# Another order of the work after the attention, and three small operations moved or joined, in a one-core transformer sandwich

## The diff under test

Four things. The scheduler still takes the event that can begin first, but among equals now the one with the longest remaining chain of planned spans and lags (`to_end`), corrected by a constant per group of events (`URGENT`); ranks no longer count, except -1 for what the hand-written order holds. Many planned spans get other values. The mixer's norms lose h_centre and h_norm on VectorE; ScalarE applies them with two activations, and for that VectorE gives the negative mean and GpSimd its product with the inverse deviation. The offsets go from VectorE to GpSimd. The bias is held as a high and a low part in two rows of fp32r and added by one product. The waits for the turned tiles are for each of four tiles and no longer for the last one alone, as the order of tiles is free.

```diff
-                bout = sb(mx, "bout", [P, D])
-                first_row = sb(mx, "first_row", [P, P])
+                bout = sb(mx, "bout", [P, D], F32R)
+                one_rows = sb(mx, "one_rows", [P, P], F32R)
...
-            put("DVE", 0.28, "h_centre", ch, n, k, after=(("h_stats", ch, n, k),), rank=0)
-            put("DVE", 0.6, "h_norm", ch, n, k, after=(("h_rstd", ch, n, k), ("h_centre", ch, n, k)), rank=0)
+            put("ACT", 0.65, "h_norm", ch, n, k, after=(("h_rstd", ch, n, k),), rank=0)
...
-                    put("DVE", 0.45, "cos_scan", ch, n, k, after=[("cos_in", ch, n, k)] + before, rank=0)
+                    put("DVE", 0.7, "cos_scan", ch, n, k, after=[("cos_in", ch, n, k)] + before, rank=0)
...
-        put("DVE", 0.9, "p_sq", after=(("chan_in",), ("full", 1, 0, 1)), rank=3)
+        put("DVE", 2.8, "p_sq", after=(("chan_in",), ("full", 1, 0, 1)), rank=3)
...
-        put("DVE", 1.0, "scales", after=(("side_lo", 2), ("p_sq",), ("full", 1, 0, 8)), rank=3)
+        put("ACT", 1.0, "bout_hi", after=(("mixer_in",),), rank=1)
+        put("DVE", 0.75, "bout_lo", after=(("bout_hi",),), rank=1)
+        put("DVE", 3.2, "scales", after=(("side_lo", 2), ("p_sq",), ("full", 1, 0, 8)), rank=3)
...
-        put("DVE", 0.5, "offsets", 0, after=[("y_rstd", 2, tau) for tau in range(TB)], rank=1)
+        put("POOL", 1.2, "offsets", 0, after=[("y_rstd", 2, tau) for tau in range(TB)], rank=1)
...
+        URGENT = {('boundary', 0, 0): 9, ('boundary', 1, 0): 387, ('boundary', 1, 1): -19, ('boundary', 2, 0): 48, ('boundary', 2, 1): 43, ('boundary', 3, 0): -31,
+                  ('boundary', 3, 1): -139, ('dequant', 0, 0): -9, ('evict', 0, 0): 238, ('ffn', 1, 0): -44, ('ffn', 1, 1): 32, ('ffn', 3, 0): -133,
+                  ('ffn', 3, 1): 43, ('lora', 0, 0): 296, ('mixer', 0, 0): 344, ('mixer', 1, 0): 23, ('weights', 1, 0): -155, ('weights', 1, 1): -54,
+                  ('weights', 3, 0): -86, ('weights', 3, 1): -189}
...
+            to_end[e] = plan[e][1] + max((plan[e][4] + to_end[f] for f in users[e]), default=0.0)
...
-            e = min(ready, key=lambda e: (max(todo[e][0], idle[plan[e][0]]), todo[e][1], todo[e][2]))
+            e = min(ready, key=lambda e: (max(todo[e][0], idle[plan[e][0]]), min(todo[e][1], 0), -to_end[e] - URGENT.get(part_of(*e), 0), todo[e][2]))
...
+                    link(nc.gpsimd.tensor_tensor(inv_dev[:, both], var_eps[:, both], neghalf[:, 0:B], ALU.pow))
+                    nc.gpsimd.tensor_tensor(shift_h[:, both], less_mean[:, both], inv_dev[:, both], ALU.mult).then_inc(sem("h_rstd"), 1)
...
+                elif what == "h_norm":
+                    k = i[2]
+                    after(act, e, "h_rstd", *i)
+                    for j in range(B * k, B * k + B):
+                        ins = nc.scalar.activation(hn[:, j * C:(j + 1) * C], ht[:, j * C:(j + 1) * C], ACT.Identity, bias=shift_h[:, j:j + 1],
+                                                   scale=inv_dev[:, j:j + 1])
+                    ins.then_inc(sem("h_norm"), 1)
...
+                    nc.vector.tensor_scalar(less_mean[:, B * k:B * k + B], mmv[:, B * k:B * k + B, 0], -1.0, None, ALU.mult)
...
-                    nc.tensor.matmul(wout_bank(tau), first_row[rows, :], bout[rows, :], start=False, stop=True).then_inc(sem("wout"), 1)
+                    nc.tensor.matmul(wout_bank(tau), one_rows[rows, :], bout[rows, :], start=False, stop=True).then_inc(sem("wout"), 1)
```

More of the change, by code:

```diff
@@ L427, in products @@
                 for part in range(3):
-                    start = [("w_lo", s, ch, m, g), ("xt_lo", s - 1, TB * ch + TB - 1), *free] if part == 0 else []
+                    start = [("w_lo", s, ch, m, g), *turned_tiles(s - 1, ch), *free] if part == 0 else []
                     main(0.235 * len(parts_of(s, part)), "gate_up", s, ch, m, g, part, after=start + [("lora_x", ch)] * (s == 1 and part == 2))
@@ new lines, in part_of @@
+        def part_of(what, *i):
+            if what in ("q_in", "q_shift", "q_scale", "q_keep"):
+                return "dequant", 0, 0
+            if what in ("w_in", "w_hi", "w_lo"):
+                return "weights", i[0], i[1]
+            if what in ("gate_first", "gate_up", "silu", "full", "h_hi", "h_lo", "down"):
+                return "ffn", i[0], i[1]
+            if what in ("y_stats", "y_rstd", "x_sum", "x_stats", "x_rstd", "xn", "xt", "xt_hi", "xt_mix", "xt_lo"):
+                return "boundary", i[0], i[1] // TB
+            if what in ("win", "wout"):
+                return "boundary", 1 + (what == "wout"), i[0] // TB
+            if what in ("part", "sum", "y_full"):
+                return "evict", 0, 0
+            if what in ("merged", "merge", "d_keep", "lora_xa", "lora_xh", "lora_x"):
+                return "lora", 0, 0
+            if what == "carry" or what[0:2] == "p_" or what in ("bout_hi", "bout_lo", "turns", "scales", "decay", "offsets", "out", "mixer_in") or not i or what[0:4] == "side" or what[-2:] == "wo" or what[0:2] == "o_":
+                return "other", 0, 0
+            return "mixer", i[0], 0
@@ L541, in sandwich @@
+        to_end, unplaced = {}, {e: len(users[e]) for e in plan}
+        last_ones = [e for e in plan if not unplaced[e]]
+        while last_ones:
+            e = last_ones.pop()
+            to_end[e] = plan[e][1] + max((plan[e][4] + to_end[f] for f in users[e]), default=0.0)
+            for d in {d for d in plan[e][2] if d in plan}:
+                unplaced[d] -= 1
+                if not unplaced[d]:
+                    last_ones.append(d)
         ready = [e for e in plan if not missing[e]]
@@ L1476, in flow_step @@
                         after(pe, e, "side_lo", k)
-                    after(pe, e, "xt_lo", 0, TB * ch + TB - 1)
+                    for tile in turned_tiles(0, ch):
+                        after(pe, e, *tile)
                     if ch:
@@ L1496, in flow_step @@
                         if m == 0 and g == 0:
-                            after(pe, e, "xt_lo", s - 1, TB * ch + TB - 1)
+                            for tile in turned_tiles(s - 1, ch):
+                                after(pe, e, *tile)
                         if q >= 3:
```

105 lines of the change are left out of this document (56 added, 49 removed).

## What the kernel has to compute

```python
x = x + layernorm(attention(layernorm(x)))        # 32 heads, rotary, causal
x = x + layernorm(ffn_lora(layernorm(x)))         # hidden 1376, gate/up/down, rank 16
x = x + layernorm(mixer(layernorm(x)))            # 4 layers of 64 channels
x = x + layernorm(ffn_4bit(layernorm(x)))         # weights unpacked from 4 bits and scaled

def mixer(x):
    h = x @ Win.T + bin
    for l in range(4):
        y = silu(layernorm(h, ln1_w, ln1_b))
        h = h + sconv(y) * scl                    # a complex decaying scan along the tokens
        y = layernorm(h, ln2_w, ln2_b)
        h = h + silu(y @ w1.T + b1) @ w2.T + b2
    return layernorm(h, lnl_w, lnl_b) @ Wout.T + bout
```

## Where the time went without the edit

| | before |
|---|---|
| median of three runs | 838.98 us |
| profiled execution, its own time | 840.07 us |
| its span, first to last instruction | 838.3 us |
| TensorE busy | 764.3 us (91%) |
| VectorE busy | 559.1 us (67%) |
| GpSimd busy | 447.6 us (53%) |
| ScalarE busy | 342.9 us (41%) |
| mean granted clock of TensorE | 0.967 |

### Its profile

One profiled execution on the slowest core, in us unless ns is written; L12 is line 12 of the kernel. 1 busy time (PEld: TensorE's weight loads), 2 busy tenths in 40 slices (PEclk: granted clock), 3 DMA queues, 4 the chain that ended last, 5 costly groups with the idle time before them and its releaser, 6 DMA issues. The chain is left out here.

```text
span 838.3 us, 12915 instructions
## 1 busy us (share of the span) xinstructions
PE 764.3 (91%) x4483; PEld 555.4 (66%) x4483; DVE 559.1 (67%) x1189; ACT 342.9 (41%) x575; POOL 447.6 (53%) x595
## 2 busy tenths in 40 slices
PE   3999899999988987979998999998989999899995
PEld 2888655555545555758776778775778776578873
DVE  4543677777766369797948787977887977730015
ACT  5111356666666454533333434324443423233510
POOL 4343232443343235754667866847786867474732
PEclk9999899999999998999999999999899999799998
DMA  9002746555470021554673434432154423142301
GB/s 310 7 1 76 236 129 214 177 177 176 158 244 1 1 97 32 179 167 125 192 241 113 135 113 143 132 123 89 39 171 143 119 88 95 38 140 74 91 1 50
DMA packets 56945, 101.38 MB, mean 121 GB/s; under 512 B 13616, under 2 KB 17200, under 8 KB 54704
## 3 DMA queue, kind: packets, MB, share of 16 engines
q1 hardware_dynamic: 53616, 82.21, 31.9%
q0 software_dynamic: 2304, 16.78, 5.5%
q10 hardware_dynamic: 960, 1.57, 0.7%
HBM read 74.58 MB, written 27.00 MB: 121 GB/s over the span
## 5 line engine op out<-in xcount | busy, mean ns | idle before, releaser
L1509 PE MATMUL psum<-xt_hi,wgu_hi 128*128 128x512 f32 (+1 forms) x352 | 142.1, 404 | 2.5 <-POOL wd_lo L783 1.5
L1509 PE MATMUL psum<-xt_hi,wgu_lo 128*128 128x512 f32 (+1 forms) x352 | 142.0, 403 | 0.0
L1509 PE MATMUL psum<-xt_lo,wgu_hi 128*128 128x512 f32 (+1 forms) x352 | 140.5, 399 | 0.0
L783 POOL TENSOR_TENSOR wgu_lo<-raw,wgu_hi 128x512 fp32r<-128x512 f32 (+1 forms) x88 | 116.9, 1332 | 35.7 <-ACT wgu_hi L922 35.2
L1299 DVE TENSOR_REDUCE negmax<-psum 128x2 f32<-128x1024 f32 (+3 forms) x128 | 104.3, 823 | 40.0 <-PE psum L1415 38.9
L820 POOL TENSOR_SCALAR_AFFINE_SELECT probs<-probs 128x256 f32<-128x256 f32 x128 | 52.4, 409 | 121.5 <-ACT probs L979 121.1
L979 ACT ACTIVATE probs<-psum 128x1024 f32<-128x1024 f32 (+3 forms) x128 | 89.6, 710 | 52.2 <-PE psum L1612 50.1
L783 POOL TENSOR_TENSOR wd_lo<-raw,wd_hi 128x512 fp32r<-128x512 f32 (+1 forms) x44 | 59.9, 1370 | 47.6 <-ACT wd_hi L929 47.6
L922 ACT ACTIVATE wgu_hi<-raw 128x512 fp32r<-128x512 f32 (+1 forms) x88 | 54.3, 618 | 73.4 <-PE psum L1506 44.7
L1142 DVE TENSOR_TENSOR hf<-sg,psum 128x512 f32<-128x512 f32 (+1 forms) x44 | 30.1, 683 | 75.2 <-PE psum L1509 63.0
L1529 PE MATMUL psum<-wd_hi,h_hi 128*128 128x512 f32 (+1 forms) x176 | 74.0, 420 | 5.4 <-DVE y L1151 2.9
(11 more groups left out here) (209 smaller groups left out, 1583.8 us busy)
## 6 DMA issues: line engine op xcount, KB each, us to landing
raw<-full SPq DMA_DIRECT2D x60, 256.0 KB, 2.7
raw<-in_gu_t SPq DMA_DIRECT2D x40, 256.0 KB, 2.9
stage_w<-in_w SPq DMA_DIRECT2D x30, 256.0 KB, 2.9
full<-stage_w SPq DMA_DIRECT2D x30, 256.0 KB, 2.8
xt_hi<-turned POOLq DMA_DIRECT2D x7, 1024.0 KB, 5.1
xt_lo<-turned POOLq DMA_DIRECT2D x7, 1024.0 KB, 7.4
turned<-w_hi SPq DMA_DIRECT2D x52, 128.0 KB, 3.1
turned<-w_lo SPq DMA_DIRECT2D x26, 128.0 KB, 2.4
```

The costliest lines, as they stand in the source:

```text
L783: nc.gpsimd.tensor_tensor(lo, src, hi.bitcast(F32), ALU.subtract).then_inc(sem("w_lo"), 1)
L1509: ins = nc.tensor.matmul(bank[q % 3][0:n, :], (wgu_hi, wgu_lo)[hi_w][:, q % 4, k, 0:n], XT[hi_x][:, k, ch * 512:ch * 512 + 512], start=ite ...
```

## Expected

The prediction took TensorE, busy for 91% of the span, as the bound. Its terms, -4.8 - 5.8 - 4 - 4 - 3 + 3 = -18.6 us from 838.98, gave 820.4, say 820 us, range 805 to 837.

## Timing with the edit

Change in run time: -3.1%.

The changed kernel takes 813.86 us, median of four executions (809.47 to 816.13), against 838.87 us of the kernel before beside it: a ratio of 0.9694 with the interval 0.9647 to 0.974. On another chip, beside three of the experiments, it took 814.14 us, a ratio of 0.9733 (0.971 to 0.9757). The forecast of 820 us named the right direction and was 6 us too cautious; 813.86 lies in its range. What follows shows that the total was better foreseen than its parts.

A forecast was written before the change was run, and what follows sets the result against it.

The forecast's parts named there:

- (a): Output bias of eight tiles as one split fp32r product instead of fp32: 4.8 us less on TensorE.
- (e): First FFN: measured spans and a large bonus keep the LoRA merges ahead in VectorE's queue, 3 us less.
- (b): End of half 0's mixer, 577 to 594 us: offsets off VectorE remove a TensorE wait and half-clock time, -5.8 us.
- (c): Mixer norms applied by ScalarE: mixer ends some 5 us earlier, worth 4 us at 706 to 735.
- (d): First boundary, 300 to 336 us: longest chain first puts half 0 and lora_b ahead, 4 us less.
- (f): Whole order of four queues: new stalls where a planned span is wrong, 3 us more.
- The end of half 1's mixer: 706 to 735 us: 4 us from (c), plus the bias saving of half the tiles in (a).
- Rival 2: Slower: the norms' longer road through GpSimd and ScalarE sets both mixers' ends; 845 us, chance 0.13.
- Rival 1: Only bias and offsets' idle time come, the new order gains and loses equally; 831 us, chance 0.28.
- The first LoRA product: Sign of being right, at the first boundary: this product starts at about 325 us.
- under 5: Sign of being right: TensorE's waits for the merges come to less than 5 us.
- the last xt_lo of each second boundary: Sign of being right: it comes less than 8 us after the last down product's start.

The follow-up runs named there:

- bias_kept: Changed kernel with bout and one_rows as plain fp32, so a slow fp32 bias product, with plan and every instruction's place unchanged; 814.03 us, ratio 0.9722.
- off_vec: Changed kernel with the offsets computed by VectorE again, planned span 0.5; 816.79 us, ratio 0.9765.
- norms_vec: Changed kernel with the norms' h_centre and h_norm back on VectorE, same table of urgencies; 834.77 us, ratio 0.9986.
- norms_vec_fit: norms_vec with the URGENT table refitted by random draws, kept where the plan ended earlier; 823.34 us, ratio 0.9826.
- ops_only: Kernel before with the three operation changes (norms, offsets, bias) but its old scheduler key, spans and waits; 831.43 us, ratio 0.996.
- rank_key: Changed kernel with the scheduler's old key (earliest start, rank, code order), everything else new; 833.23 us, ratio 0.9973.
- order_only: Changed kernel's scheduler with norms and offsets on VectorE and the fp32 bias as before; 834.05 us, ratio 0.9979.
- bias_fp32: Changed kernel with a plain fp32 bias product, its preparation removed and wout's planned span 1.9 instead of 1.35; 826.53 us, ratio 0.9879.

## Looking back

### Why the prediction came out as it did

The total was right, the additivity under it was not. The step that failed is the sum: (a) to (e) were priced one by one on the order of before and added. (a), (b) and (c) together were to bring 14.6 us, and the three operations alone brought 0.4%; (d) and (e) were to bring 7, and the order alone brought 0.2%. Together they brought 25.0. What was missing in the working is that operations and order price each other. That the sum came within 6 us of the result is in good part luck: as the list shows, terms that brought nothing or a loss stand beside gains that no term named.

- **(a) Bias, -4.8.** Mis-sized in the trace, and nothing that could be told in the time. A record takes 0.79 us where I took the LoRA product's 0.40; a tile's output and bias still got 0.63 us shorter (1.91 to 1.28). What I overlooked is that the records of two tiles run side by side: 3.8 us, not 4.8. bias_kept shows no difference in the time.
- **(b) Offsets, -5.8.** The wait of 2.9 us is gone, off_tmp runs on GpSimd in 0.20 us steps at 578.9, and half 1 of the first FFN is 8.1 us shorter. But off_vec says that the new order alone moves them out of half 0's boundary; what GpSimd saves is 4.0 us of half 1's stage in one trace, and in the time nothing clear of the intervals.
- **(c) Norms, -4.** Direction and engine right. hn is on ScalarE at 0.426 us (estimated 0.40), and VectorE's busy time fell by 25.5 us. The formula of the Trainium skill, "ScalarE: Activation LUTs", "What ACT_TABLE_LOAD costs", gives 280 + 0.833 x 64 + 93 = 426 ns, an estimate, and the trace agrees (423/426/443). The way to the gain is wrong: I took a mixer that ends 5 us earlier, and to its last transpose it is as long as before (108.7 and 109.3 us, 100.3 and 100.2); only strand 0 of half 1 is shorter, by 5.9 us. The size is wrong too: 20.6 us by norms_vec, 9.2 by norms_vec_fit, and in ops_only the stages gain 5.7 and 1.9 us with all three operations. The rule of the Trainium skill, "ScalarE: Activation LUTs", "Rules for kernel authors", additions and multiplications to VectorE, would have had the kernel with norms on VectorE faster; its reason there is VectorE's speed per element in bf16, and these norms are fp32. Here that kernel is slower in both forms, with VectorE busy for 84% and 75% of the mixers in norms_vec, so the measurement decides against the rule in this place.
- **(d) First boundary, -4.** The size came: the first FFN starts 5.8 us earlier, 5.1 from 300 on. Its mechanism came in part. The fourth tile's chain takes 12.4 us, against 13.5 before (not 14.1: the row at 328.98 holds two tiles, and the fourth's xt_lo ends at 329.67), and its projection is evicted 1.0 us earlier. Some 3 us more lie behind it, where the LoRA products run at full clock and no transposes stand among them; one of these products before and after:

```profile
330.38 0.63 PE L1360 MATMUL psum<-xt_lo,lora_a_hi 128*128 128x512 f32 x1
327.36 0.39 PE L1411 MATMUL psum<-xt_lo,lora_a_hi 128*128 128x512 f32 x1
```

- **(e) First FFN, -3.** It came out the other way, +3.9. The step that failed is that measured spans and a bonus would keep the merges ahead: the waits for them are still 5.2 us, behind p_abs, the doubling steps and one xt_lo of half 1 (0.69 us), other waits took the place of the rest (idle 8.6 us as before), and the half clock went from 3.4 to 10.2 us. Whether half 1's tiles, late by design, add to this is not shown: rank_key, with the tiles early, has a short half 0, ops_only, with the tiles early too, has not.
- **(f) Slips, +3.** The loss of (e) is of that kind and size, and no other stage has one.
- **The end of half 1's mixer.** I expected 4 us and half of the bias, and the stage gave 12.7. What I did not see is the bank: the fourth tile's output product waits for the first tile's xt_lo, so two boundaries follow each other behind strand 0. In the earlier trace rows they stand there, xt_lo at 717.34 and the last bias product at 721.33.
- **The rivals.** Rival 2 (the norm's longer road) did not come: TensorE waits 0.8 us for hn. ScalarE itself waits 17.0 us for shift_h; what a shorter wait would give was not tried. Rival 1 put 831 on the sure parts alone, and the changed kernel is 17 us below that. ops_only's 831.43 only looks like it: it is 4.7 us under the 836.14 of before on its chip, not 7.7, and in its trace, 8.7 us shorter than before's, 3.5 us stand at the eviction near 300 already.
- **The signs.** The first LoRA product stands at 327.0, not 325; merge waits of 5.2 just miss "under 5"; the last xt_lo of each second boundary ends with the last down product, as asked, but before it ended 0.9 and 4.0 us after that product's start, which also met the sign.

Open stays whether a better table would make order_only or norms_vec as good as the changed kernel (one other table was tried for norms_vec, none for order_only), how bias_fp32's 12 us divide between the span and the missing preparation steps, and what the new key gives with the old spans; the last two were not tried.

### What to carry to other kernels

Where an order is planned from spans, price a change to the operations and to the order together: parts that are worth 0.4% and 0.2% alone gave 3% in each other's company, and two spans corrected without a new table lost 18 us. To learn what an operation itself costs, change it and keep every instruction's place, as in bias_kept; a new plan around it measures the plan. And before pricing the end of a stage, look for a buffer that makes two of its chains follow each other.

### What the runs showed of the hardware

Two output products of 64 rows each, on different halves of TensorE's rows, run at the same time: their records start 0.01 us apart, and a pair takes 1.29 us from its first record to the next product, against 1.28 for a single one.

Small VectorE operations have two prices: the 128x4 multiplication of the offsets took 0.15 us at its shortest and up to 1.27 in off_vec, and 0.20 on GpSimd every time; less_mean (128x2) took 0.169 to 1.152 us. In a plan with one span for each, this is what can't be met.

Executions of one kernel differ by 1% together with the granted clock: off_vec's at 0.978 to 0.983 and those at 0.973 lie some 8 us apart with the same instructions in the same order, more than the offsets are worth.
